# Logits by way of DRAM: more places for the scratch, weight loads in pieces, and a new order of the copies, the exps and the chain steps

## The chip, the cores and the metric

One Trainium2 chip, all 8 of its cores. Each core computes its own 4 of the 32 batch rows; the cores exchange nothing. The metric is device time in microseconds (us) of the slowest core, the median of several runs.

## The reference

One pre-norm transformer layer on x of shape (32, 256, 128). Attention has 16 heads of width 8 and clipped relative positions on the keys and on the values; the feed-forward layer has 8 experts, all computed, of which each token weighs its best two:

```
x = x + attn(layernorm(x));  x = x + ffn(layernorm(x))
dist  = clip(k - q, -64, 64) + 64
score = q.k / sqrt(8) + q.rel_emb_k[dist];  p = softmax(score)
ctx   = p.v + p.rel_emb_v[dist];            attn = ctx @ W_out + b_out
ffn   = sum over 8 experts of  w_e(token) * (silu(x @ w0_e) * (x @ w1_e)) @ wo_e
```

## The kernel before

A core treats its 4 batches as 8 units of 128 queries, and a unit as 8 **slots** of two heads, 64 slots in all (`NS`). Every engine's program walks the slots two at a time; two slots are called a **pair** here (pair 0 is slots 0 and 1), and there are 32 pairs with attention work. From slot 28 on each pair also carries one expert of the feed-forward layer of an earlier batch; after slot 64 only experts are left. What stands in which pair is written out by hand: the loops at the end of each engine's program give the order inside a pair, and the tables `PRE`, `POST`, `EV_AT`, `CTX_AT` and so on give a slot, relative to the batch, and a half of that slot (0 or 1) to each step of a batch's **chain** (`place`, which makes a half-slot number, `hs`). An engine runs its own program strictly in that order and waits on semaphores.

**The relative-key logits** can't be formed in the order in which they are needed: TensorE (PE) gives them by distance, and the scores want them by key. So they pass through a scratch in DRAM, `lscr`. In pair p, PE makes the logits of pair p+3 (`rel_logits`, into `RB` and an odd bank: `H1`, and from slot 28 on `PT`); VectorE (DVE) copies half of them into `lrow` (`take_logits`, L972), ScalarE (ACT) the other half (L821). SyncE (SP) stores pair p+3's rows (`store_logits`, issued at L306) and then loads pair p+2's skewed rows back into `bias` (`load_bias`, issued at L317). One queue carries all of this and the weight loads. The scratch had two places for each of the two query halves, and the store waits in L304:

```
if q >= 2:
    sp.wait_ge(s_br[(q - 2) % 4], 16 * ((q - 2) // 4 + 1))
```

that is, until the load of pair q-2 has landed. The zero margins of a place (`lscr<-pT`) are written once, two of 256 KB at the start and two behind the first stores.

**A pair on the engines.** PE makes the scores of the pair into `SA` and `SB_` and the logits of pair p+3 (L538, L531), then stacks and hidden layers that are due, then the transposes of the two slots before (`transposes`, L589), with chain steps between them, and at the end of some pairs the products with the relative values (`value_products`, L606) or the context (`context`, L623, L626). All transposes go through one bank, `PT`: the second slot's wait until ACT has copied the first (`take_pT`, L843). The chain steps share one bank, `LX`. DVE adds the bias to the scores and finds the row minimum (`head_logits`, L984, two each for `SA` and `SB_`), and at the end of its pair takes the value rows (`own_rows`, L995). ACT runs the exps of the pair's first slot, then copies the first transposed slot, then the exps of the second slot, then copies the second (L829 and L843 in turn):

```
if slot < NS:
    exps(slot)
chain(2 * slot)
if 2 <= slot < NS + 2:
    take_pT(slot - 2)
```

**The chain of a batch** before its attention is sums, normalise, `rows_T` (L466), `project` (L475), `hi_parts` and `lo_parts`, four stacks (L485, L497 to L500), `values` (L522); behind its attention `CX0`, `CX1` (L731), `CN_T` (L738), `OUT_PROJ` (L745), `NORM2`, `XS` (L753), `GATE` (L760), `GATE_SUM`, `WEIGHTS`. POOL splits the 1 MB of `w0` and of `w1` into a high and a low part (`split`), each loaded by one DMA into tiles that are free until then (`ffn`, `wo_sb`); `wo` follows by one DMA when that is done.

Of the kernel before, what the change touches and what calls it, by code (L numbers as in the profile page):

```python
# [27 lines left out]
R = 64  # L28
# [85 lines left out]
def layer_program(nc, x, w_qkv, small, sel_in, ek_win, pick_in, w0, w1, wo, out):  # L114
    ctx = ExitStack()
    with ctx:
# [89 lines left out]
        lscr = nc.dram_tensor("lscr", [NC, 2, P, 4, PITCH], F32, kind="Internal").ap()  # L206
# [4 lines left out]
        def by_key(c, half):  # L211

            return bass.AP(lscr.tensor, (c * 2 + half) * P * IST + P - 1, [[IST - 1, P], [PITCH, 4], [1, WIN]])
# [13 lines left out]
        s_raw = [sem(f"s_raw{i}") for i in range(2)]  # L227
        s_zero, s_mh, s_bz, s_val0 = sem("s_zero"), sem("s_mh"), sem("s_bz"), sem("s_val0")
        s_lm = [sem(f"s_lm{c}") for c in range(NC)]
# [13 lines left out]
        s_lw = [sem(f"s_lw{i}") for i in range(2)]  # L243
# [41 lines left out]
        def _(sp):  # L285
# [8 lines left out]
            for i in range(2):  # L294
                sp.dma_start(lscr[0, i, :, :, WIN:PITCH], zv).then_inc(s_lm[0], 16)
# [29 lines left out]
            for i in range(2):  # L325
                sp.dma_start(lscr[1, i, :, :, 0:P], zv).then_inc(s_lm[1], 16)

            for slot in range(SLOTS):
# [5 lines left out]
                if slot in W_SLOT:  # L334
                    i = W_SLOT.index(slot)
                    sp.dma_start(raw_w[i].rearrange("p (n h) -> p n h", n=NE), (w0, w1)[i].rearrange("n e h -> e n h")).then_inc(s_raw[i], 16)
                if slot == WO_SLOT:
                    sp.wait_ge(s_part, 16)
                    sp.dma_start(wo_sb[:, :, :, :], wo.rearrange("n (m p) e -> p n m e", p=P)).then_inc(s_wo_in, 16)
# [10 lines left out]
        def _(gp_):  # L350
# [49 lines left out]
            def split(i, quarter):  # L400
# [3 lines left out]
                if quarter == 0:  # L404
                    gp_.wait_ge(s_raw[i], 16)
# [13 lines left out]
            for slot in range(SLOTS):  # L419
# [19 lines left out]
                for i in range(2):  # L439
                    if SPLIT_SLOT[i] <= slot < SPLIT_SLOT[i] + 4:  # L440
                        split(i, slot - SPLIT_SLOT[i])

        @block.tensor
        def _(pe):
# [209 lines left out]
            def output(j):  # L654
# [5 lines left out]
                if j == 0:  # L660
                    pe.wait_ge(s_wo_in, 16)
# [130 lines left out]
        def _(act):  # L792
# [39 lines left out]
            def take_pT(s):  # L832
# [4 lines left out]
                if s == SL:  # L837
# [3 lines left out]
                    act.wait_ge(s_lm[1], 32)  # L841
# [52 lines left out]
            for slot in range(0, SLOTS, 2):  # L894
# [6 lines left out]
                if slot < NS:  # L901
                    exps(slot)
# [330 lines left out]
```

## Time and profile before

| | |
|---|---|
| median of 3 runs | 290.47 us (289.38 to 291.13) |
| the profiled execution | 292.25 us, span 290.4 us on its slowest core (core 1) |
| spans of the 8 cores | 282.1 to 290.4 us |
| PE busy | 232.0 us, 80% of the span |
| DVE, ACT, POOL busy | 177.8, 141.4, 43.3 us |
| DMA | 32.97 MB, 113 GB/s over the span |

The span runs from the first to the last instruction of the slowest core; the profiled execution's time is 1.85 us longer, for what lies around it. Every number of the trace below is of that core. An idle time in brackets is that of the instruction's engine just before it, with the work that ended it.

### The profile page before, as it was taken

How to read it: one execution, taken by the hardware profiler on the slowest of the kernel's cores; microseconds unless marked ns; L12 is line 12 of the kernel's file. 1: busy time of each engine (PE TensorE's matmuls, PEld its weight loads, DVE VectorE, ACT ScalarE, POOL GpSimd, SP SyncE). 2: the span in 40 equal slices, each digit the busy share in tenths (PEclk: the TensorE clock that was granted, in tenths of full speed). 3: DMA queues.
4: the chain of work that ended last, by engine and by line, in shares of the span. 5: the costliest groups of instructions: out<-in, count | busy, mean ns of one | idle time of the engine just before them, and what ended most of it. 6: DMA issues, size and time to landing. Idle time of an engine off the chain costs nothing.

```text
span 290.4 us, 6767 instructions; the slowest of 8 cores (282.1 to 290.4 us)
## 1 busy us (share of the span) xinstructions
PE 232.0 (80%) x2513; PEld 199.3 (69%) x2513; DVE 177.8 (61%) x599; ACT 141.4 (49%) x299; POOL 43.3 (15%) x63
## 2 busy tenths in 40 slices
PE   4751585687676778888799889888988998997995
PEld 1331363577465556778789879687987887897994
DVE  2552442424535565465786889667778955758985
ACT  1233465444645765254666775575675564122220
POOL 6050378630011102000111020000002000002000
PEclk9595555557977955597999999999999999999999
DMA  6637967673367333343334334543655000000000
GB/s 158 213 121 182 226 209 201 211 204 110 111 158 204 112 111 109 108 111 111 109 93 128 110 110 111 131 131 108 160 147 165 0 20 3 2 0 3 20 0 18
DMA packets 42016, 32.97 MB, mean 113 GB/s; under 512 B 1792, under 2 KB 41088, under 8 KB 41856
## 3 DMA queue, kind: packets, MB, share of 16 engines
q1 hardware_dynamic: 41552, 32.01, 39.6%
q10 hardware_dynamic: 432, 0.53, 0.9%
q8 instruction: 20, 0.33, 0.5%
q14 instruction: 12, 0.10, 0.1%
HBM read 18.38 MB, written 14.17 MB: 112 GB/s over the span
## 4 chain that ended last, share of the span: by engine, by line
PE 61%; DVE 15%; issue 9%; DMA 6%; ACT 5%; SPq 1%; POOL 1%; DVEq 0%; ACTq 0%; POOLq 0%
PE gx_b L606 10%; PE pt_b L589 9%; PE gx_b L664 6%; PE gx_b L623 6%; DVE sneg L984 4%; PE h_b L649 4%; DMA bias<-lscr 3%; ACT pT L843 3%; PE sa_b L538 3%; PE h_b L651 3%; PE h_b L650 3%; PE gx_b L626 3%; PE rb_b L664 2%; DMA mown<-ek_win 2%; ACT prob L829 2%
## 5 line engine op out<-in xcount | busy, mean ns | idle before, releaser
L829 ACT ACTIVATE prob<-sneg,nmax 128x256 f32<-128x256 f32 x128 | 57.9, 502 | 21.5 <-DVE nmax L984 21.4
L589 PE MATMUL pt_b<-small_sb,prob 128*128 128x128 f32 x256 | 47.0, 315 | 14.1 <-ACT pT L843 13.9
L984 DVE CUSTOM_DVE_ANT_0 sneg<-sa_b,bias 128x256 f32<-128x256 f32 x64 | 24.5, 420 | 42.1 <-PE sa_b L538 31.7
L589 PEld LDWEIGHTS pt_b<-small_sb,prob 128*128 128x128 f32 x256 | 34.5, 163 | 19.8 <-ACT prob L829 12.6
L843 ACT ACTIVATE pT<-pt_b 128x512 f32<-128x512 f32 x64 | 37.8, 591 | 20.8 <-PE pt_b L589 20.4
L995 DVE TENSOR_TENSOR mown<-gx_b,own 128x1024 f32<-128x1024 f32 x16 | 19.6, 1224 | 29.9 <-PE gx_b L606 29.9
L606 PE MATMUL gx_b<-pT,evt 128*64 128x128 f32 x384 | 32.0, 331 | 3.9 <-ACT pT L843 2.3
L649 PE MATMUL h_b<-xw_hi,w_hi 128*128 128x256 f32 x104 | 34.0, 327 | 0.1
L606 PEld LDWEIGHTS gx_b<-pT,evt 128*64 128x64 f32 x384 | 27.6, 170 | 7.7 <-issue 6.8
L651 PE MATMUL h_b<-xw_hi,w_lo 128*128 128x256 f32 x104 | 29.3, 282 | 0.0
L650 PE MATMUL h_b<-xw_lo,w_hi 128*128 128x256 f32 x104 | 29.2, 281 | 0.0
L664 PE MATMUL gx_b<-wo_sb,ffn 128*128 128x128 f32 x200 | 27.5, 282 | 0.5 <-DVE mown L995 0.4
L538 PE MATMUL sa_b<-qk 32*128 32x256 f32 x64 | 18.6, 372 | 11.1 <-DVE nmax L984 6.9
L664 PEld LDWEIGHTS gx_b<-wo_sb,ffn 128*128 128x128 f32 x200 | 25.2, 197 | 0.9 <-DVE mown L995 0.9
L984 DVE CUSTOM_DVE_ANT_0 sneg<-sb_b,bias 128x256 f32<-128x256 f32 x64 | 24.3, 417 | 0.0
L538 PEld LDWEIGHTS sa_b<-qk 32*128 32x128 f32 x64 | 11.3, 218 | 18.3 <-issue 11.2
L649 PEld LDWEIGHTS h_b<-xw_hi,w_hi 128*128 128x128 f32 x104 | 19.8, 190 | 3.1 <-DVE ffn L1065 0.4
L623 PE MATMUL gx_b<-pT,val 128*32 128x128 f32 x512 | 21.4, 288 | 0.4 <-DVE resid L1083 0.4
L850 ACT ACTIVATE ffn<-h_b 128x512 f32<-128x512 f32 x26 | 15.4, 591 | 10.2 <-PE h_b L651 10.2
L1083 DVE SCALAR_TENSOR_TENSOR resid<-gx_b,wf,resid 128x128 f32<-128x128 f32 x50 | 15.1, 343 | 8.0 <-PE gx_b L664 8.0
L650 PEld LDWEIGHTS h_b<-xw_lo,w_hi 128*128 128x128 f32 x104 | 19.9, 191 | 0.0
L651 PEld LDWEIGHTS h_b<-xw_hi,w_lo 128*128 128x128 f32 x104 | 19.6, 189 | 0.0
(154 smaller groups left out, 467.0 us busy)
## 6 DMA issues: line engine op xcount, KB each, us to landing
lscr<-lrow SPq DMA_DIRECT2D x32, 384.0 KB, 3.3
bias<-lscr SPq DMA_DIRECT2D x32, 384.0 KB, 4.6
lscr<-pT SPq DMA_DIRECT2D x4, 256.0 KB, 5.2
pT<-vscr SPq DMA_DIRECT2D x1, 1024.0 KB, 6.2
ffn<-w SPq DMA_DIRECT2D x1, 1024.0 KB, 10.8
wo_sb<-w SPq DMA_DIRECT2D x1, 1024.0 KB, 8.8
resid<-x SPq DMA_DIRECT2D x4, 128.0 KB, 3.6
out<-resid SPq DMA_DIRECT2D x4, 128.0 KB, 2.8
```

What stands on the lines that cost most here:

```text
L538: return mm(SCORE[s % 2][:, S * i:S * i + S], qk[rows, b % 2, g, 0, P * c:P * c + P], qk[rows, b % 2, g, 1, :], start=True, stop=True)
L589: last = tr(PT[:, S * kc + P * i:S * kc + P * i + P], prob[:, s % 4, i, P * kc:P * kc + P], ident)
L606: last = mm(GX[64 * par:64 * par + 64, P * a:P * a + P], evt[:, c, at, :], pT[:, w % 2, kc, :, 8 * t:8 * t + 8], start=(k == 0), stop=(k = ...
L623: mm(GX[32 * m:32 * m + 32, P * g:P * g + P], val[:, b % 2, kc, 4 * g + m, :], pT[:, w % 2, kc, 4 * g + m, :], start=(kc == 0), stop=False)
L649: mm(o_m, w01_hi[:, i, e, cols], xw_hi[:, b % 2, :], start=True, stop=False)
L650: mm(o_m, w01_hi[:, i, e, cols], xw_lo[:, b % 2, :], start=False, stop=False)
L651: last = mm(o_m, w01_lo[:, i, e, cols], xw_hi[:, b % 2, :], start=False, stop=True)
L664: last = mm(OUTB[k][:, D * c:D * c + D], act_of[j % RING][:, S * m + P * c:S * m + P * c + P], wo_sb[:, e, m, :], start=(m == 0), stop=(m ...
L829: f(prob[:, s % 4, i, :], sneg[:, s % 2, i, :], ACT.Exp, bias=nmax[:, s % 2, i:i + 1], scale=-1.0).then_inc(s_exp, 1)
L843: f(pT[:, w % 2, :, h0:h0 + 5:4, :], PT[:, :].rearrange("p (c h q) -> p c h q", c=NC, h=2), ACT.Copy).then_inc(s_pt, 1)
L984: V.tensor_tensor_reduce(out=sneg[:, s % 2, i, :], in0=SCORE[s % 2][:, S * i:S * i + S], in1=bias[:, q % 4, 2 * (s % 2) + i, col:col + S], ...
L995: V.tensor_tensor(mown[:, 4 * half:4 * half + 4, :, :].rearrange("p a h (e q) -> p (a h) e q", e=2), GX[:, :].rearrange("p (k q) -> p k q" ...
```

## The change

The scratch gets four places for each query half (8 in all), so that a place comes round after 8 pairs and the store waits for a load only from pair 8 on, and then for one of 8 pairs before. Four margins are written at the start and the other four one a pair. `w0`, `w1` and `wo` are loaded in four pieces of 256 KB each, one a pair. On ACT the copy of a transposed slot now stands ahead of the exps. On DVE `own_rows` moves from the end of its pair to the middle of the next, behind the first two `head_logits`. The chain steps move by half a pair or more.

```diff
-PRE = {"SUMS": (-16, 0), "NORM": (-14, 1), "ROWS_T": (-13, 0), "PROJECT": (-12, 0), "HI_LO": (-12, 1),
-       "STACK0": (-8, 0), "STACK1": (-8, 0), "STACK2": (-6, 0), "STACK3": (-4, 0), "VALUES": (-2, 0)}
-POST = {"CX0": (14, 0), "CX1": (22, 0), "CN_T": (23, 0), "OUT_PROJ": (24, 0), "NORM2": (25, 0), "XS": (25, 1),
-        "GATE": (26, 0), "GATE_SUM": (27, 0), "WEIGHTS": (27, 1)}
+PRE = {"SUMS": (-16, 0), "NORM": (-14, 0), "ROWS_T": (-12, 0), "PROJECT": (-11, 0), "HI_LO": (-10, 0),
+       "STACK0": (-8, 0), "STACK1": (-8, 0), "STACK2": (-6, 0), "STACK3": (-4, 0), "VALUES": (-9, 0)}
+POST = {"CX0": (14, 0), "CX1": (22, 0), "CN_T": (23, 0), "OUT_PROJ": (24, 1), "NORM2": (25, 1), "XS": (26, 1),
+        "GATE": (27, 0), "GATE_SUM": (28, 0), "WEIGHTS": (28, 1)}
...
-W_SLOT = (1, 4)
-SPLIT_SLOT = (5, 10)
-WO_SLOT = 16
+W_SLOT = (0, 8)
+SPLIT_SLOT = (4, 12)
+WO_SLOT = 18
...
-        lscr = nc.dram_tensor("lscr", [NC, 2, P, 4, PITCH], F32, kind="Internal").ap()
+        lscr = nc.dram_tensor("lscr", [NC, 4, P, 4, PITCH], F32, kind="Internal").ap()
...
-                if q >= 2:
-                    sp.wait_ge(s_br[(q - 2) % 4], 16 * ((q - 2) // 4 + 1))
+                if q >= 8:
+                    sp.wait_ge(s_br[q % 4], 16 * (q // 4 - 1))
...
+                if slot in (0, 2, 4, 6):
+                    margin(1, slot // 2)
+                for i in range(2):
+                    k = (slot - W_SLOT[i]) // 2
+                    if slot % 2 == 0 and 0 <= k < 4:
+                        sp.dma_start(raw_w[i][:, 512 * k:512 * k + 512].rearrange("p (n h) -> p n h", n=2),
+                                     (w0, w1)[i].rearrange("n e h -> e n h")[:, 2 * k:2 * k + 2, :]
+                                     ).then_inc(s_raw[4 * i + k], 16)
...
@@ scalar @@
-                if slot < NS:
-                    exps(slot)
                 if slot == CONST_SLOT:
...
                 if 2 <= slot < NS + 2:
                     take_pT(slot - 2)
+                if slot < NS:
+                    exps(slot)
...
-                if slot < NS:
-                    exps(slot + 1)
                 chain(2 * slot + 2)
                 if 2 <= slot < NS + 2:
                     take_pT(slot - 1)
+                if slot < NS:
+                    exps(slot + 1)
@@ vector @@
                 if slot < NS:
                     head_logits(slot)
+                for half in EV.get(slot - 1, []):
+                    own_rows(*half)
                 if slot + LEAD < NS:
                     take_logits(slot + LEAD)
...
-                for half in EV.get(slot + 1, []):
-                    own_rows(*half)
```

How the instructions stand. First SP's queue from the first load of the logits on. Before:

```order
L317 DMA bias<-lscr 128x4x192 [waits s_lm0,s_bz,s_lw0]
L317 DMA bias<-lscr 128x4x192 [waits s_lw1]
L306 DMA lscr<-lrow 512x1x192 [waits s_br0,s_la,s_ld]
L324 DMA resid<-x 128x2x128
L326 DMA lscr<-pT 512x1x128 x2
L306 DMA lscr<-lrow 512x1x192 [waits s_br1,s_la,s_ld]
L317 DMA bias<-lscr 128x4x192 [waits s_lw0]
L336 DMA ffn<-w 128x8x256
L306 DMA lscr<-lrow 512x1x192 [waits s_br2,s_la,s_ld]
```

and now:

```order
L324 DMA bias<-lscr 128x4x192 [waits s_lm0_0,s_bz,s_lw0]
L324 DMA bias<-lscr 128x4x192 [waits s_lw1]
L313 DMA lscr<-lrow 512x1x192 [waits s_la,s_ld]
L331 DMA resid<-x 128x2x128
L313 DMA lscr<-lrow 512x1x192 [waits s_la,s_ld]
L324 DMA bias<-lscr 128x4x192 [waits s_lm0_1,s_lw2]
L299 DMA lscr<-pT 512x1x128
L343 DMA ffn<-w 128x2x256
L313 DMA lscr<-lrow 512x1x192 [waits s_la,s_ld]
L324 DMA bias<-lscr 128x4x192 [waits s_lw3]
```

`s_br` counts loads that have landed, `s_lw` stores, `s_lm` margins. The store's wait for a load is gone from these rows, and a margin and a quarter of `w0` stand behind each load.

ACT, one pair of the stretch without experts. Before:

```order
L821 ACTIVATE lrow<-h_b 128x384 [waits s_lw1,s_l_ps1]
L829 ACTIVATE prob<-sneg,nmax 128x256 [waits s_ttr,s_pt_ps]
L829 ACTIVATE prob<-sneg,nmax 128x256 [waits s_ttr]
L843 ACTIVATE pT<-pt_b 128x2x2x128 [waits s_pt_ps]
L829 ACTIVATE prob<-sneg,nmax 128x256 [waits s_ttr,s_pt_ps]
```

and now:

```order
L834 ACTIVATE lrow<-h_b 128x384 [waits s_lw3,s_l_ps1]
L823 ACTIVATE qk_hi<-qk 128x512 [waits s_stk_ps2,s_stk_ps3,s_stk_ps1,s_lo,s_stk_ps0,s_qk32]
L858 ACTIVATE pT<-pt_b 128x2x2x128 [waits s_pt_ps]
L842 ACTIVATE prob<-sneg,nmax 128x256 [waits s_ttr,s_pt_ps]
L842 ACTIVATE prob<-sneg,nmax 128x256 [waits s_ttr]
```

`s_ttr` counts DVE's `head_logits`, `s_pt_ps` PE's transposes. The copy (`pT`) no longer stands behind the exps (`prob`), so it no longer waits for DVE's work of the pair.

PE, the steps of batch 0's chain in pairs 12 and 13. Before:

```order
L500 MATMUL gx_b<-qk_lo,sel 128x256
L745 MATMUL lx_b<-small_sb,xs 128x128 x2
L589 MATMUL pt_b<-small_sb,prob 128x128 x8
L753 MATMUL lx_b<-small_sb,cn 128x128 x2
L606 MATMUL gx_b<-pT,evt 64x128 x8
...
L486 MATMUL lx_b<-qk_lo,sel 128x256
L760 MATMUL lx_b<-small_sb,xs 128x8 x2
L589 MATMUL pt_b<-small_sb,prob 128x128 x8
```

and now:

```order
L513 MATMUL gx_b<-qk_lo,sel 128x256
L602 MATMUL pt_b<-small_sb,prob 128x128 x4
L758 MATMUL lx_b<-small_sb,xs 128x128 x2
L602 MATMUL pt_b<-small_sb,prob 128x128 x4
L619 MATMUL gx_b<-pT,evt 64x128 x8
...
L499 MATMUL lx_b<-qk_lo,sel 128x256
L602 MATMUL pt_b<-small_sb,prob 128x128 x4
L766 MATMUL lx_b<-small_sb,cn 128x128 x2
L773 MATMUL lx_b<-small_sb,xs 128x8 x2
L602 MATMUL pt_b<-small_sb,prob 128x128 x4
```

The output projection (L745, now L758) leaves its place right behind the stacks and comes between the two slots' transposes; `XS` (L753, now L766) moves from the end of pair 12 to pair 13, and `GATE` (L760, now L773) stands right behind it.

## Rows read from the trace of the kernel before

**Rows 1.** Windows by stage: length, busy (instructions) of each engine, clock, DMA.

```profile
25.90:66.20 40.30, 26.83 (x166) 20.56 (x167) 17.04 (x67) 21.00 (x45) 21.35 (x22) 0.51 0.75 207
66.20:124.00 57.80, 42.94 (x463) 34.91 (x462) 28.77 (x117) 30.31 (x67) 4.60 (x7) 0.73 0.46 128
124.00:240.00 116.00, 105.21 (x1363) 95.19 (x1363) 87.97 (x307) 71.88 (x156) 6.26 (x10) 0.99 0.40 109
```

**Rows 2.** SyncE's own waits over the span: total, times, longest.

```profile
SPq L304 <- DMA bias<-lscr: 63.7, 15, 5.6
```

**Rows 3.** Timeline of SyncE in pairs 2 and 3 (L306 stores, L317 loads): start, us.

```profile
36.80 0.61 SPq L317 DMA_DIRECT2D bias<-lscr  x1
43.08 0.52 SPq L306 DMA_DIRECT2D lscr<-lrow  x1
43.70 0.55 SPq L317 DMA_DIRECT2D bias<-lscr  x1
```

**Rows 4.** Timelines of DVE, ACT and PE in pair 4.

```profile
50.47 0.42 DVE L984 CUSTOM_DVE_ANT_0 sneg<-sa_b,bias 128x256 f32<-128x256 f32 x1 [5.41 <-issue]
...
51.30 0.91 ACT L829 ACTIVATE prob<-sneg,nmax 128x256 f32<-128x256 f32 x2 [2.83 <-DVE nmax L984]
52.12 0.57 ACT L843 ACTIVATE pT<-pt_b 128x512 f32<-128x512 f32 x1
...
52.84 1.09 PE L589 MATMUL pt_b<-small_sb,prob 128*128 128x128 f32 x4 [3.95 <-ACT pT L843]
```

**Rows 5.** Timeline of PE in pairs 1 to 3.

```profile
32.31 1.22 PE L714 MATMUL lx_b<-small_sb,pT 128*128 128x128 f32 x4 [2.16 <-ACT pT L905]
34.83 0.66 PE L466 MATMUL lx_b<-small_sb,xn 128*128 128x128 f32 x2 [1.30 <-DVE xn L942]
...
37.00 2.08 PE L475 MATMUL lx_b<-xnT,wqkv_sb 128*128 128x256 f32 x4
...
40.71 1.09 PE L589 MATMUL pt_b<-small_sb,prob 128*128 128x128 f32 x4 [0.78 <-ACT pT L843]
...
45.18 1.09 PE L589 MATMUL pt_b<-small_sb,prob 128*128 128x128 f32 x4 [1.51 <-ACT pT L843]
```

**Rows 6.** DMA issues on the page: KB each, us to landing; and one window.

```profile
lscr<-lrow SPq DMA_DIRECT2D x32, 384.0 KB, 3.3
bias<-lscr SPq DMA_DIRECT2D x32, 384.0 KB, 4.6
lscr<-pT SPq DMA_DIRECT2D x4, 256.0 KB, 5.2
...
ffn<-w SPq DMA_DIRECT2D x1, 1024.0 KB, 10.8
```

**Rows 7.** Window of the stretch in which the first weights are loaded.

```profile
30.00:40.00 10.00, 6.47 (x27) 4.64 (x26) 6.35 (x27) 4.80 (x12) 5.45 (x5) 0.50 0.99 246
```

**Rows 8.** Timeline of PE in pairs 6 to 13.

```profile
68.20 0.63 PE L589 MATMUL pt_b<-small_sb,prob 128*128 128x128 f32 x4 [1.52 <-ACT pT L843]
...
81.07 0.63 PE L589 MATMUL pt_b<-small_sb,prob 128*128 128x128 f32 x4 [1.12 <-ACT pT L843]
...
89.83 0.66 PE L466 MATMUL lx_b<-small_sb,xn 128*128 128x128 f32 x2 [2.74 <-DVE xn L942]
...
106.15 1.23 PE L745 MATMUL lx_b<-small_sb,xs 128*128 128x128 f32 x4 [0.68 <-ACT qk L814]
...
115.35 1.02 PE L760 MATMUL lx_b<-small_sb,xs 128*128 128x8 f32 x4 [0.69 <-ACT qk L814]
```

**Rows 9.** Waits over the span: total, times, longest.

```profile
PE lx_b L753 <- DVE cn L1029: 4.2, 4, 1.5
PE lx_b L731 <- DVE val L962: 3.6, 3, 1.7
```

**Rows 10.** The page's groups: DVE's own value rows, duration and idle before.

```profile
L995 DVE TENSOR_TENSOR mown<-gx_b,own 128x1024 f32<-128x1024 f32 x16 | 19.6, 1224 | 29.9 <-PE gx_b L606 29.9
```

**Rows 11.** Timeline of ACT in pair 20, with experts: the logits' copy.

```profile
164.64 0.49 ACT L821 ACTIVATE lrow<-pt_b 128x384 f32<-128x384 f32 x1 [0.75 <-PE pt_b L531]
```

More of the change, by code:

```diff
@@ L204, in odd_bank, with by_key @@
             return H1 if s + 2 <= FFN_SLOT else PT
-        lscr = nc.dram_tensor("lscr", [NC, 2, P, 4, PITCH], F32, kind="Internal").ap()
+        lscr = nc.dram_tensor("lscr", [NC, 4, P, 4, PITCH], F32, kind="Internal").ap()
         IST = 4 * PITCH
         vscr = nc.dram_tensor("vscr", [3 * P, HD], F32, kind="Internal").ap()
-        def by_key(c, half):
-            return bass.AP(lscr.tensor, (c * 2 + half) * P * IST + P - 1, [[IST - 1, P], [PITCH, 4], [1, WIN]])
+        def by_key(c, i):
+            return bass.AP(lscr.tensor, (c * 4 + i) * P * IST + P - 1, [[IST - 1, P], [PITCH, 4], [1, WIN]])
         def value_windows():
@@ L226, in layer_program @@
         s_part, s_wo_in = sem("s_part"), sem("s_wo_in")
-        s_raw = [sem(f"s_raw{i}") for i in range(2)]
+        s_raw = [sem(f"s_raw{i}") for i in range(8)]
         s_zero, s_mh, s_bz, s_val0 = sem("s_zero"), sem("s_mh"), sem("s_bz"), sem("s_val0")
-        s_lm = [sem(f"s_lm{c}") for c in range(NC)]
+        s_lm = [[sem(f"s_lm{c}_{i}") for i in range(2)] for c in range(NC)]
         s_vscr, s_sign, s_eighth, s_own, s_rsel = (sem(n) for n in ("s_vscr", "s_sign", "s_eighth", "s_own",
@@ L242, in layer_program @@
         s_ld, s_la = sem("s_ld"), sem("s_la")
-        s_lw = [sem(f"s_lw{i}") for i in range(2)]
+        s_lw = [sem(f"s_lw{i}") for i in range(4)]
         s_br = [sem(f"s_br{i}") for i in range(4)]
@@ L293, in _, with margin @@
             sp.wait_ge(s_zero, 1)
-            for i in range(2):
-                sp.dma_start(lscr[0, i, :, :, WIN:PITCH], zv).then_inc(s_lm[0], 16)
+            def margin(c, k):
+                cols = (slice(WIN, PITCH), slice(0, P))[c]
+                sp.dma_start(lscr[c, k, :, :, cols], zv).then_inc(s_lm[c][k // 2], 16)
+            for k in range(4):
+                margin(0, k)
             sp.wait_ge(s_vscr, 48)
@@ L324, in _ @@
             sp.dma_start(resid[:, 1, :, :], x_v[1]).then_inc(s_x[1], 16)
-            for i in range(2):
-                sp.dma_start(lscr[1, i, :, :, 0:P], zv).then_inc(s_lm[1], 16)
             for slot in range(SLOTS):
@@ L333, in _ @@
                     load_bias(x_ // 2 - 1)
[L334 to L339, printed above, removed]
+                if slot in (0, 2, 4, 6):
[6 more added lines that the diff above has]
+                                     ).then_inc(s_raw[4 * i + k], 16)
+                k = (slot - WO_SLOT) // 2
+                if slot % 2 == 0 and 0 <= k < 4:
+                    if k == 0:
+                        sp.wait_ge(s_part, 16)
+                    sp.dma_start(wo_sb[:, 2 * k:2 * k + 2, :, :],
+                                 wo.rearrange("n (m p) e -> p n m e", p=P)[:, 2 * k:2 * k + 2, :, :]
+                                 ).then_inc(s_wo_in, 16)
                 if slot == 8:
@@ L403, in split @@
                 raw = raw_w[i]
-                if quarter == 0:
-                    gp_.wait_ge(s_raw[i], 16)
+                gp_.wait_ge(s_raw[4 * i + quarter], 16)
                 gp_.tensor_copy(w_hi[:, cols], raw[:, cols]).then_inc(s_part, 1)
@@ L439, in _ @@
                 for i in range(2):
-                    if SPLIT_SLOT[i] <= slot < SPLIT_SLOT[i] + 4:
-                        split(i, slot - SPLIT_SLOT[i])
+                    k = (slot - SPLIT_SLOT[i]) // 2
+                    if slot % 2 == 0 and 0 <= k < 4:
+                        split(i, k)
         @block.tensor
@@ L660, in output @@
                 if j == 0:
-                    pe.wait_ge(s_wo_in, 16)
+                    pe.wait_ge(s_wo_in, 64)
                 for c in range(NC):
@@ L840, in take_pT @@
                     act.wait_ge(s_far_ps, 2)
-                    act.wait_ge(s_lm[1], 32)
+                    for c in range(NC):
+                        for i in range(2):
+                            act.wait_ge(s_lm[c][i], 32)
                 h0 = heads_of(n)[0]
@@ L970, in take_logits @@
                 if q >= 3:
[L971 removed]
+                    dve.wait_ge(s_lw[(q - 3) % 4], 16 * ((q - 3) // 4 + 1))
                 V.tensor_copy(lrow[:, q % 3, 0:2, :],
```

13 lines of the change are left out of this document (6 added, 7 removed).

## The prediction

> **What bounds the kernel now.** I read the stages first [rows 1]: windows that begin where DVE starts pair 0 (25.9 us), pair 6 (66.2) and pair 14 (124.0, the first with an expert), up to 240. The reader is to see three different limits. From 25.9 to 66.2 PE is busy 26.83 of 40.30 us and its clock is at the lower level, 1.2 GHz (0.51), nearly throughout, while the DMA engines are at 0.75: six pairs take 6.7 us each. From 66.2 to 124.0 DMA is at 0.46, no engine is full (PE 42.94 of 57.80), the clock is mixed (0.73), and eight pairs take 7.2 us each. From 124.0 on PE is busy 105.21 of 116.00 us at the full clock: there PE is the bound, and little can be won.
>
> Then SyncE's waits and its timeline [rows 2, 3]: a store waits for the landing of a load 15 times, 63.7 us in all. Most of that delays nobody. In the early pairs it does: load 3 is issued at 36.80, behind store 4; store 5 waits for load 3 to land and is issued at 43.08; load 4 stands behind it in the queue, at 43.70. So loads follow one another like links of a chain, 6.9 us apart. What that does to the engines is in pair 4 [rows 4]: DVE sits idle for 5.41 us until the bias is there at 50.47, ACT's exps wait 2.83 for DVE, the copy of a transposed slot stands behind them in ACT's program (52.12), and so PE, which needs that copy to reuse the bank, stands still for 3.95 us. A late load thus stops PE by way of the order on ACT.
>
> Last, PE's own waits [rows 5, 8, 9], since what the early lateness costs, and what the middle stage loses, must show there: every one is named with what ended it, and most are a chain step that asks for the bank `LX` or for an input that another engine has only just begun.
>
> **The change, term by term.** The sum is against the profiled execution, 292.25 us (span 290.4 and 1.85 around it), which is 1.78 above the median of the runs; I take the gain from the one and subtract it from the other.
>
> *Early pairs, 25.9 to 66.2.* With the new places no store waits for a load here, so a load is issued once the logits of its pair and of the next are stored: about 2 us into the pair two before its own (DVE's first two operations and its copy, then two issues of about 0.55 each [rows 3, 4]). It lands 4.6 us after that [rows 6], or some 7 in traffic, and two pairs of over 5 us cover it. Then PE's waits go as follows. The 3.95 [rows 4] shrinks to a bank turn, the copy alone: 0.78 [rows 5], so -3.17. The 1.51 likewise, -0.73. The wait of 2.16 for the constant `farT` [rows 5] was behind exps of 0.91; the copy now comes first, and I leave 0.6 of it: -1.56. The 1.30 of `rows_T` goes, as that step is one pair later: -1.30. `project`, 2.08 long, now stands between two transposes and covers one turn: -0.78. Together -7.54. Against it: `values` moves into pair 3, two small matmuls like the 1.23 of L745 [rows 8] of which a turn hides 0.78, +0.45; the first load shares the queue with a store and x that used to come behind it, which I price at +0.5 (the bounds are 0, as the load still leads the queue, and 1.6, the 384 KB of the store at the 246 GB/s of [rows 7]); and margins and weights beside the round trip, another +0.5. I take **-6.0**, with -9 and 0 as ends.
>
> Does DMA allow it? A pair now moves a store and a load of 384 KB, a margin of 256 KB and a weight piece of 256 KB [rows 6]: 1.31 MB, at the 246 GB/s which the engines gave at a share of 0.99 [rows 7] 5.3 us. PE's part of a pair in this stage, six pairs in 40.3-6.0, is 5.7. That fits by 0.4 us, no more, and only pairs 0 to 3 have both; from pair 4 the margin is gone (4.3 us). The Trainium skill ("DMA: Bandwidth & Descriptors", Bandwidth) has a rule against this edit: batch transfers to 1 MiB or more, since each pays a fixed part of about 2 us; by it the twelve pieces in place of three transfers would cost 9 times 2, an estimate of 18 us of DMA time, and this term would be near nothing. The trace tells against it as long as transfers overlap: the whole of `w0` took 10.8 us beside other traffic [rows 6], and the queue still moved 246 GB/s with transfers of 384 and 256 KB in it [rows 7].
>
> *Pairs 6 to 13, 66.2 to 124.0.* Here nothing waits for DMA. Of PE's waits I strike: 1.52 and 1.12 for a copy behind exps, down to 0.78 each, -1.08 [rows 8]; 2.74 of `rows_T`, of which some 0.5 may stay, -2.2; 0.68 and 0.69, `OUT_PROJ` and `GATE` behind a stack in `LX`, -1.37; the 1.7 of L731 behind `values` [rows 9], down to 0.3, -1.4; one of the four L753 waits, for which I take 0.4, below their mean of 1.05 [rows 9]. That is -6.5. New waits: `GATE` now stands right behind `XS` on PE, and ACT copies `XS` only after a copy of 0.57 and exps of 0.91 [rows 4], so PE waits about 1.5 where a turn of 0.78 was due anyway, +0.7; and `CN_T` falls in one half-slot with the `values` of the batch two on, so DVE must empty `LX` between them, +0.5. I take **-5.3**. A gain from the clock isn't in it.
>
> *Experts, from 124.0.* What is left of L731, 3.6-1.7, and of L753, 4.2-0.4 [rows 9], is 5.7 us of PE time. PE is busy nine tenths, so a wait removed is nearly time won; but DVE, busy 87.97 of 116 [rows 1], is late next, and the exps now end later on ACT and `tanh` behind them. I take six tenths, **-3.4**, the tail's longest wait (1.5) included.
>
> *At nothing:* `own_rows`, 1.22 us sixteen times [rows 10], changes places with two `head_logits`; the scores come earlier and the logits' copy later by as much, and the copy has a pair to spare. SP's extra issues, about 0.6 each, lie in its waits; without those the queue would hold back loads. POOL splits a quarter a pair and is busy 4.60 of 57.80 [rows 1]; its parts are due at slot 28.
>
> Sum: -6.0-5.3-3.4 = -14.7. So 290.47-14.7 = **275.8 us** (277.5 for a profiled execution).
>
> **The rivals.** *A: DMA stays the bound of the early pairs.* If the queue gives not 246 but the 207 GB/s of that stage [rows 1], 1.31 MB take 6.3 us, pairs 0 to 3 take 25.3, and DVE reaches pair 4 no earlier than now (50.47-25.9 = 24.6). For it: the margin of 0.4 us above. Against: the 246. The first term goes: 281.8. The skill's rule on batching, above, would make this one come true.
>
> *B: the clock rises too.* From 66.2 to 124.0 a mean of 0.73 means that 54% of the time, 31 us, is at 1.2 GHz; PE is busy three quarters of it, and at 2.4 GHz that work takes half: 11.5 us at most. For it: PE gets denser, and from 124 on, where it is dense, the clock is at 0.99. Against: the early stage stays idle often enough. With three quarters of it, 267.
>
> *C: slower, by the exps.* An exp pair of 0.91 [rows 4] now stands behind the copy, at the end of ACT's pair, and ahead of the next pair's copy of the logits, which in the expert pairs empties the very bank that PE transposes into. If PE waited that long in each of the 18 pairs, 16.4 us would be added, and the result is 292.2. The point that decides: ACT's idle time before that copy, 0.75 in a pair with nothing behind its transposes [rows 11]. That is 0.16 short, and only one pair in four is of that kind, so I expect under 1 us.
>
> *D: no change.* The waits struck from PE's list return at its next step, because one bank for transposes and one for the chain still serialise: 289 to 292.
>
> **How the numbers follow.** The forecast, 272 to 280, has 0.55; A 0.16; B 0.16; D 0.06; C 0.07. Half a per cent is about what a measurement can tell (the runs spread by 0.3% on either side). Faster by over 0.5%, below 289.0: 0.86. Same 0.07, slower 0.07. For the range I take A with its first pairs slowed further, and most of B, and leave out C, D and the low end of B, about 0.19: 266 to 287.
>
> **What would show it.** Right: no wait of SP for a load in the early pairs; DVE starts pair 4 near 45 and pair 6 near 60; PE's waits for the copy at 0.8 or below; L731 and L753 without waits; no clock change needed. Wrong: loads landing over 8 us after issue in pairs 1 to 4 (A); PE waiting in the expert pairs for ACT's copy of the logits (C); or a stretch from pair 6 to 13 still 55 us or more long (D).

## The result and the profile after

The changed kernel takes **276.99 us** (median of four runs, 275.79 to 279.76) where the kernel before takes 290.54: a ratio of 0.955 with an interval of 0.947 to 0.963. In some executions the cores of one die lag behind the other's: such executions are in none of the times and ratios given here, and the table below takes the other die's four cores for E4, E6 and E12. The profiled execution took 277.6 us. First the page after, with its span and TensorE's share:

```profile
span 275.8 us, 6781 instructions; the slowest of 8 cores (267.9 to 275.8 us)
PE 226.1 (82%) x2513; PEld 195.0 (71%) x2513; DVE 181.3 (66%) x599; ACT 140.0 (51%) x299; POOL 43.4 (16%) x63
```

The windows by stage, cut where DVE starts pairs 0, 6 and 14 (so pair 6, forecast near 60, starts at 56.35), as in [rows 1] (length, busy of PE, weight load, DVE, ACT, POOL, clock, DMA share, GB/s):

```profile
25.46:56.35 30.89, 23.25 (x166) 18.80 (x167) 18.14 (x66) 20.13 (x44) 15.96 (x16) 0.61 0.92 252
56.35:105.91 49.56, 40.05 (x465) 32.70 (x465) 27.31 (x108) 30.01 (x65) 10.21 (x14) 0.75 0.63 169
105.91:221.65 115.74, 102.57 (x1335) 91.77 (x1334) 88.78 (x303) 69.35 (x152) 6.24 (x10) 0.99 0.40 110
```

Against [rows 1] the first stage is 9.4 us shorter and the second 8.2 (the third ended at a round time there and ends at pair 31 here, so its lengths don't compare). But each is one core of eight, and the cores of one execution differ by 8 us. For what follows I therefore took the same three stages in every core's trace, from TensorE's first score product (L538, now L551) of pairs 1, 6, 14 and 31, and its idle time in each, that is the time with neither a matmul nor a weight load; the table holds means over the cores. Busy time is length less idle; the clock is the mean granted, 1.00 for 2.4 GHz and 0.50 for 1.2 GHz. E1 to E12 are the experiments below.

```
           pairs 1-5          pairs 6-13         pairs 14-30
           long idle clock    long idle clock    long  idle clock
before     35.8 11.2 0.55     55.9 14.6 0.77     112.1 10.2 0.99
after      28.1  6.0 0.65     46.1  9.6 0.87     115.3 13.0 0.99
E1         28.1  6.1 0.68     45.0  9.8 0.90     112.7 11.5 0.99
E2         29.9  6.3 0.62     47.9 10.7 0.85     114.0 12.2 0.99
E3         30.2  5.6 0.54     55.5 14.2 0.75     114.4 12.7 1.00
E4         29.7  6.8 0.63     45.5  9.4 0.87     115.0 12.9 0.99
E5         28.4  6.4 0.67     45.1  9.8 0.89     111.2 10.9 0.99
E6         26.3  5.5 0.82     42.5  7.3 0.97     115.4 12.9 0.99
E7         31.0  8.2 0.66     46.1  9.5 0.86     115.2 12.9 0.99
E8         25.8  5.2 0.82     53.2 11.2 0.83     114.7 12.7 1.00
E9         25.0  5.1 0.84     41.4  7.1 1.00     110.5 10.3 1.00
E10        33.1  9.0 0.56     54.8 14.8 0.80     111.4 10.1 1.00
E11        33.9  9.7 0.59     52.7 12.8 0.80     110.3 10.4 1.00
E12        30.5  6.5 0.60     50.2 13.1 0.87     109.9 10.1 1.00
```

So the early pairs gave 7.7 us and the middle 9.8, more than was forecast, and the expert pairs, which were to give 3.4, *cost* 3.2. That is the question of most experiments below. What the table leaves out changed little: the mean core reaches pair 1 0.6 us later than before (27.4 against 26.7) and takes 0.4 longer from pair 31 to its end.

**Early pairs.** SyncE's waits, then its timeline in pairs 1 to 3, then pair 4 on DVE, ACT and PE:

```profile
SPq L311 <- ACT lrow L834: 85.8, 22, 6.4
...
SPq L313 <- DVE lrow L987: 32.3, 27, 3.6
...
SPq L323 <- DMA lscr<-pT: 7.0, 2, 3.6
```

```profile
31.98 0.57 SPq L299 DMA_DIRECT2D lscr<-pT  x1
...
34.77 0.53 SPq L313 DMA_DIRECT2D lscr<-lrow  x1
38.80 0.36 SPq L324 DMA_DIRECT2D bias<-lscr  x1
...
40.90 0.52 SPq L313 DMA_DIRECT2D lscr<-lrow  x1
41.52 0.65 SPq L324 DMA_DIRECT2D bias<-lscr  x1
```

```profile
43.48 0.42 DVE L999 CUSTOM_DVE_ANT_0 sneg<-sa_b,bias 128x256 f32<-128x256 f32 x1 [3.15 <-DMA bias<-lscr]
...
42.95 0.60 ACT L858 ACTIVATE pT<-pt_b 128x512 f32<-128x512 f32 x1
44.00 0.91 ACT L842 ACTIVATE prob<-sneg,nmax 128x256 f32<-128x256 f32 x2 [0.44 <-DVE nmax L999]
...
43.70 1.09 PE L602 MATMUL pt_b<-small_sb,prob 128*128 128x128 f32 x4 [1.36 <-ACT pT L858]
```

The store's wait for a load [rows 2] is gone: a store now waits for the logits that it stores. DVE starts pair 4 at 43.48, 7.0 us earlier than in [rows 4], though again on the arrival of the bias, whose load went out at 38.80. ACT's copy, now ahead of the exps, begins 0.5 us before DVE has that bias, so that PE waits 1.36 where it waited 3.95. That is the mechanism forecast, though 0.78 was to be left. The last line of SyncE's waits is new: the load of pair 4 could have followed the store of 34.77, but it needs the second half's margins, of which the later was issued at 31.98, and stood 3.5 us until that landed. It happens twice, for pairs 4 and 6.

**The waits that were to go, and those that came.** TensorE's own, over the span:

```profile
PE pt_b L602 <- ACT pT L858: 7.3, 9, 1.4
...
PE gx_b L619 <- ACT pT L858: 4.7, 6, 0.8
PE gx_b L677 <- DVE mown L1010: 4.0, 8, 0.6
...
PE gx_b L636 <- DVE resid L1098: 2.2, 2, 1.6
PE lx_b L773 <- ACT xs L899: 1.5, 2, 1.3
PE lx_b L751 <- DVE val L977: 1.5, 2, 1.0
PE lx_b L766 <- DVE cn L1044: 1.4, 1, 1.4
```

and of the kernel before, the same waits:

```profile
PE pt_b L589 <- ACT pT L843: 13.9, 11, 3.9
...
PE gx_b L606 <- ACT pT L843: 2.3, 3, 0.8
...
PE gx_b L623 <- DVE resid L1083: 0.4, 1, 0.4
PE gx_b L664 <- DVE mown L995: 0.4, 1, 0.4
```

The waits for the copy of a transposed slot (L602) went from 13.9 us to 7.3. L766 (L753 before) has one wait left of four, and L731 (now L744) none for `val`: [rows 9] is struck, as forecast. The two new waits named ahead are there: L773 (`GATE`) for `XS`, and L751 (`CN_T`) for `LX` behind `values`. Not named ahead were three that grew: L619, the products with the relative values (L606 before), from 2.3 to 4.7; `L677` (L664 before), the experts' output product, from 0.4 to 4.0; and L636, the context (L623 before), from 0.4 to 2.2. Pair 22 shows how the last two come about (DVE, then PE, in order of time within each):

```profile
161.43 1.22 DVE L1010 TENSOR_TENSOR mown<-gx_b,own 128x1024 f32<-128x1024 f32 x1
...
164.31 0.17 DVE L1062 TENSOR_SCALAR gs<-ge 128x2 f32<-128x2 f32 x1
...
165.89 0.17 DVE L1076 TENSOR_TENSOR wf<-wa,wb 128x16 f32<-128x16 f32 x1
165.99 0.61 DVE L1098 SCALAR_TENSOR_TENSOR resid<-gx_b,wf,resid 128x128 f32<-128x128 f32 x2
...
162.71 1.16 PE L677 MATMUL gx_b<-wo_sb,ffn 128*128 128x128 f32 x8 [0.21 <-DVE mown L1010]
...
166.65 0.64 PE L636 MATMUL gx_b<-pT,val 128*32 128x128 f32 x16 [1.64 <-DVE resid L1098]
```

`own_rows` reads `GX`, the bank in which the value products of the pair before were gathered. Moved from the end of its pair to the middle of the next, it keeps the bank until 162.65, and the output product, which accumulates in that same bank, starts at 162.71. PE has this idle in seven of the 17 expert pairs of the table; what it costs is in E1. The context needs the bank as well, once DVE has added the output product to `resid` (L1098). Ahead of that now stands the chain's step `WEIGHTS` (164.31 to 166.06), which the new table moved from the end of pair 21 into pair 22. With the old tables (E3) the wait for `resid` ahead of L636 isn't there and that of L619 is 2.3 again, so both came with the tables.

### The profile page after: what moved, and what is told of

Its sections match the earlier page's. It is cut to its first block, busy times and chain, and to the rows that moved or that the text cites. A ratio compares the mean times of both kernels' runs of the same rounds, so it can differ in the third digit from the quotient of the medians.

```text
span 275.8 us, 6781 instructions; the slowest of 8 cores (267.9 to 275.8 us)
## 1 busy us (share of the span) xinstructions
PE 226.1 (82%) x2513; PEld 195.0 (71%) x2513; DVE 181.3 (66%) x599; ACT 140.0 (51%) x299; POOL 43.4 (16%) x63
## 4 chain that ended last, share of the span: by engine, by line
PE 64%; DVE 13%; DMA 11%; ACT 6%; issue 5%; SPq 0%; DVEq 0%; ACTq 0%
PE gx_b L619 11%; PE pt_b L602 9%; PE gx_b L677 7%; PE gx_b L636 6%; PE h_b L662 4%; PE sa_b L551 4%; DMA bias<-lscr 3%; DVE mown L1010 3%; PE h_b L664 3%; PE h_b L663 3%; ACT pT L858 3%; DMA lscr<-lrow 3%; PE gx_b L639 3%; DMA lscr<-pT 2%; PE rb_b L677 2%
## 5 line engine op out<-in xcount | busy, mean ns | idle before, releaser
L858 ACT ACTIVATE pT<-pt_b 128x512 f32<-128x512 f32 x64 | 38.2, 597 | 41.7 <-PE pt_b L602 41.3
L602 PE MATMUL pt_b<-small_sb,prob 128*128 128x128 f32 x256 | 45.4, 307 | 7.4 <-ACT pT L858 7.3
L602 PEld LDWEIGHTS pt_b<-small_sb,prob 128*128 128x128 f32 x256 | 33.2, 158 | 11.5 <-issue 9.2
L619 PE MATMUL gx_b<-pT,evt 128*64 128x128 f32 x384 | 30.9, 322 | 6.1 <-ACT pT L858 4.7
L619 PEld LDWEIGHTS gx_b<-pT,evt 128*64 128x64 f32 x384 | 26.6, 165 | 10.0 <-issue 8.4
L677 PE MATMUL gx_b<-wo_sb,ffn 128*128 128x128 f32 x200 | 27.7, 282 | 4.0 <-DVE mown L1010 4.0
L664 PE MATMUL h_b<-xw_hi,w_lo 128*128 128x256 f32 x104 | 29.5, 284 | 0.0
L677 PEld LDWEIGHTS gx_b<-wo_sb,ffn 128*128 128x128 f32 x200 | 24.7, 194 | 6.1 <-DVE mown L1010 6.1
L551 PE MATMUL sa_b<-qk 32*128 32x256 f32 x64 | 18.1, 367 | 11.4 <-DVE nmax L999 7.1
L551 PEld LDWEIGHTS sa_b<-qk 32*128 32x128 f32 x64 | 11.0, 214 | 18.3 <-issue 10.8
L636 PE MATMUL gx_b<-pT,val 128*32 128x128 f32 x512 | 20.0, 274 | 2.2 <-DVE resid L1098 2.2
L664 PEld LDWEIGHTS h_b<-xw_hi,w_lo 128*128 128x128 f32 x104 | 19.8, 191 | 0.0
L1098 DVE SCALAR_TENSOR_TENSOR resid<-gx_b,wf,resid 128x128 f32<-128x128 f32 x50 | 15.1, 344 | 6.6 <-PE gx_b L677 6.1
```

Source lines behind the costliest of these rows:

```text
L551: return mm(SCORE[s % 2][:, S * i:S * i + S], qk[rows, b % 2, g, 0, P * c:P * c + P], qk[rows, b % 2, g, 1, :], start=True, stop=True)
L602: last = tr(PT[:, S * kc + P * i:S * kc + P * i + P], prob[:, s % 4, i, P * kc:P * kc + P], ident)
L619: last = mm(GX[64 * par:64 * par + 64, P * a:P * a + P], evt[:, c, at, :], pT[:, w % 2, kc, :, 8 * t:8 * t + 8], start=(k == 0), stop=(k = ...
L636: mm(GX[32 * m:32 * m + 32, P * g:P * g + P], val[:, b % 2, kc, 4 * g + m, :], pT[:, w % 2, kc, 4 * g + m, :], start=(kc == 0), stop=False)
L664: last = mm(o_m, w01_lo[:, i, e, cols], xw_hi[:, b % 2, :], start=False, stop=True)
L677: last = mm(OUTB[k][:, D * c:D * c + D], act_of[j % RING][:, S * m + P * c:S * m + P * c + P], wo_sb[:, e, m, :], start=(m == 0), stop=(m ...
```

## Experiments

**E1: own rows back at the end of the pair.** The rest of the change stays.

```diff
@@ vector @@
-                for half in EV.get(slot - 1, []):
-                    own_rows(*half)
                 if slot + LEAD < NS:
...
                 chain(2 * slot + 3)
+                for half in EV.get(slot + 1, []):
+                    own_rows(*half)
```

> The changed kernel with one part undone: DVE takes the own value rows at the end of their pair again. The stretch from pair 14 to pair 31 got longer with the change, 112.1 to 115.3 us as a mean of the cores. Theory O (own rows): in the middle of the next pair they hold the bank GX longer, and PE waits for it with the expert's output product (3.6 us in 7 waits) and with the context. Then this kernel's stretch is 108 to 111 us, the stretch from pair 6 to 14 is 1 to 2 us longer than the changed kernel's 46.1, and the time is 272 to 275. Theory X (exps): ACT's exps behind the copies make tanh late, and what follows; then the expert stretch stays at 115 and the time is 277 to 279. Theory S (steps): the chain steps moved into other pairs made those longer; then it stays at 115 too.

Two runs, 275.2 and 274.95, ratio to before 0.953 (0.945 to 0.962): by the whole time no different from the changed kernel, so the stage has to tell. The waits of PE on core 3, whose clock was 1.00 in the expert pairs, from pair 14 to 30:

```profile
PE gx_b L619 <- ACT pT L858: 3.1, 4, 0.8
PE sa_b L551 <- ACT pT L858: 3.1, 4, 0.8
PE gx_b L636 <- DVE resid L1098: 2.7, 2, 1.7
PE lx_b L751 <- DVE val L977: 1.0, 1, 1.0
```

and the same stretch of the changed kernel on core 2, also at 1.00:

```profile
PE gx_b L677 <- DVE mown L1010: 3.5, 7, 0.6
PE sa_b L551 <- ACT pT L858: 3.1, 4, 0.8
PE gx_b L619 <- ACT pT L858: 3.1, 4, 0.8
```

L677 is gone from the list. On the cores at full clock the stage takes 110.5 us here and 114.1 in the changed kernel, 3.6 less; the seven waits made up 3.5. The early pairs don't change and the middle gains 1.1.

**E2: exps ahead of the copy again on ACT.**

```diff
@@ scalar @@
+                if slot < NS:
+                    exps(slot)
                 if slot == CONST_SLOT:
...
                     take_pT(slot - 2)
-                if slot < NS:
-                    exps(slot)
                 chain(2 * slot + 1)
+                if slot < NS:
+                    exps(slot + 1)
                 chain(2 * slot + 2)
...
                     take_pT(slot - 1)
-                if slot < NS:
-                    exps(slot + 1)
```

> The changed kernel with ACT's old order: exps ahead of the copy of a transposed slot. Theory X: the expert stretch (115.3) falls to 111 or 112. Theories O and S: it stays within 1 us. All: the early stretch from pair 1 to 6 (28.1) gets 1 to 3 us longer and the one from 6 to 14 (46.1) 2 to 4, as PE waits for exps again; so 279 to 283 under O or S, 276 to 279 under X.

277.32 us (277.21 to 280.38), ratio 0.964 (0.956 to 0.971): by time no different from the changed kernel, yet each stage moved. The early and middle pairs take 1.8 us longer each, the experts 1.3 less. On the one core at full clock throughout the experts take 113.3, 0.8 less than 114.1. The new order is worth having as long as there is no expert, and costs a little from then on.

**E3: the chain's old tables** (`PRE` and `POST` as before, the rest of the change kept).

```diff
-PRE = {"SUMS": (-16, 0), "NORM": (-14, 0), "ROWS_T": (-12, 0), ...
+PRE = {"SUMS": (-16, 0), "NORM": (-14, 1), "ROWS_T": (-13, 0), ...
...
-        "GATE": (27, 0), "GATE_SUM": (28, 0), "WEIGHTS": (28, 1)}
+        "GATE": (26, 0), "GATE_SUM": (27, 0), "WEIGHTS": (27, 1)}
```

> The changed kernel with the two old tables of chain steps. If the tables bring what the prediction put down for them, the stretch from pair 6 to 14 (46.1) gets 4 to 6 us longer and the early one (28.1) 1 to 2. Theory S: the expert stretch (115.3) falls to 111 or 112, and the time is 278 to 280. Theories O and X: the expert stretch stays or rises by 1 to 4, as the waits of L731 and L753 come back, and the time is 282 to 287.

286.36 us (284.82 to 287.02), ratio 0.992 (0.985 to 0.998). The middle is as long as before, 55.5 us at 0.75. Its waits on PE over the span are those of [rows 8, 9] under new line numbers:

```profile
PE lx_b L479 <- DVE xn L957: 7.2, 3, 3.2
...
PE lx_b L766 <- DVE cn L1044: 5.1, 4, 1.5
PE lx_b L744 <- DVE val L977: 3.7, 3, 1.7
```

Without the tables the middle gives nothing, though all the rest of the change is there. The early pairs lose 2.1, and not to waits: idle is 5.6 against 6.0, the clock 0.54 against 0.65.

**E4: the store waits again for the load of two before**, with four places.

```diff
-                if q >= 8:
-                    sp.wait_ge(s_br[q % 4], 16 * (q // 4 - 1))
+                if q >= 2:
+                    sp.wait_ge(s_br[(q - 2) % 4], 16 * ((q - 2) // 4 + 1))
```

> The changed kernel, but a store of the logits waits again for the load of two pairs before; nothing else is undone. If the scratch's places are what the early stretch gained by, it goes from 28.1 us towards the 35.8 of before, to 33 or more, and the time rises by 4 to 8 us, to 281 to 285. If the order on ACT alone made PE independent of late loads, the stretch stays below 31 and the time below 280.

One run, 278.67; no interval. The wait is back on SyncE (core 0),

```profile
SPq L311 <- DMA bias<-lscr: 64.4, 20, 4.8
...
SPq L323 <- DMA lscr<-pT: 0.6, 1, 0.6
```

as long in sum as in [rows 2], and yet the early pairs take only 1.6 us more and the others nothing. Most of the stores that wait for a load delay nobody. But the 1.6 is not the whole price of the wait: the loads' wait for the margins, 6.8 us on this core of the changed kernel, is down to 0.6 here, so one wait has in part taken the place of the other.

**E7: `w0` and `w1` whole**, one DMA of 1 MB each, at pairs 0 and 4; POOL's split waits for the one landing.

```diff
-                    if slot % 2 == 0 and 0 <= k < 4:
-                        sp.dma_start(raw_w[i][:, 512 * k:512 * k + 512]...
+                    if slot % 2 == 0 and k == 0:
+                        sp.dma_start(raw_w[i].rearrange("p (n h) -> p n h", n=NE),
+                                     (w0, w1)[i].rearrange("n e h -> e n h")).then_inc(s_raw[4 * i], 16)
```

> The changed kernel, but w0 and w1 are each loaded by one DMA of 1 MB, at pairs 0 and 4, where it has four of 256 KB one a pair. If the pieces spared the early round trips, loads of the logits land 2 us later in pairs 1, 2 and 5, the stretch from pair 1 to 6 goes from 28.1 to 30 or more, and the time to 278 to 281. If a 1 MB transfer costs less in all than its pieces (the rule on batching), the stretch gets shorter, to 27, and the time is 275 or 276.

282.04 us (281.19 to 282.71), ratio 0.972 (0.965 to 0.979): some 5 us over the changed kernel. On the mean core the early pairs take 2.9 us more, and the other stages nothing. The DMA issues of this kernel,

```profile
lscr<-lrow SPq DMA_DIRECT2D x32, 384.0 KB, 3.7
bias<-lscr SPq DMA_DIRECT2D x32, 384.0 KB, 4.8
...
ffn<-w SPq DMA_DIRECT2D x1, 1024.0 KB, 8.9
```

and of the changed one:

```profile
bias<-lscr SPq DMA_DIRECT2D x32, 384.0 KB, 4.6
...
ffn<-w SPq DMA_DIRECT2D x4, 256.0 KB, 6.3
```

Four pieces of 6.3 us are together longer than one of 8.9. To that extent the Trainium skill's rule ("DMA: Bandwidth & Descriptors", Bandwidth), to batch transfers to 1 MiB, agrees with the trace. But the kernel waits for the bias, not for the weights: the load of pair 3, the first behind `w0` in the queue, takes 7.6 to 10.8 us to land on the eight cores here and 5.3 to 6.9 in the changed kernel. The kernel with six transfers fewer is the slower one; here the measurement decides for the pieces.

**E10 and E11: one half of the change alone.** E10 is the kernel before with the four places and spread margins (whole `w0`, `w1`; old tables, order on ACT and own rows); E11 is the kernel before with the new tables (whole loads and the store's wait kept, and the four places with spread margins there too). Neither is quite one part alone: in both `w1` is loaded at pair 4, where the kernel before loads it at pair 2, POOL splits in the changed kernel's pairs, and `wo` comes in four pieces. What these do by themselves was not run. E10's edit to the kernel before:

```diff
-        lscr = nc.dram_tensor("lscr", [NC, 2, P, 4, PITCH], F32, kind="Internal").ap()
+        lscr = nc.dram_tensor("lscr", [NC, 4, P, 4, PITCH], F32, kind="Internal").ap()
...
-                if q >= 2:
-                    sp.wait_ge(s_br[(q - 2) % 4], 16 * ((q - 2) // 4 + 1))
+                if q >= 8:
+                    sp.wait_ge(s_br[q % 4], 16 * (q // 4 - 1))
```

> The kernel before with one part of the change: the four places and their margins; tables, exps, own rows and whole weight loads as before. Put back alone in the changed kernel, the store's wait cost the stretch from pair 1 to 6 2.4 us, and whole loads 2.9. If the scratch is worth that by itself, the stretch goes from 35.8 to about 33 and the time to 287 or 288. If late loads were the first limit of the early stretch and the rest only followed from them, it goes to 31 and the time to 285 or less. If the other limits (PE's waits, whole loads) hold it, it stays above 34.5, and the time is that of before.

> The kernel before with the new tables of chain steps as its only part of the change, but for the weights' split in quarters at slots 4 and 12; the four places are there but the store waits as before. Undone alone, the tables cost the stretch from pair 6 to 14 9.4 us. If they bring it by themselves, that stretch goes from 55.9 to 47 or 48 and the time to 280 to 282. If they only bring it together with the copies ahead of the exps, it stays above 51 and the time above 284.

E10: 287.03 us (286.25 to 288.15), ratio 0.988 (0.983 to 0.994); the early pairs give 2.7, the middle 1.1. E11: 284.51 us (282.27 to 284.93), ratio 0.978 (0.971 to 0.986); early 1.9, middle 3.2, and in the experts at full clock 109.8 against 110.7 before. So the tables give a third of the middle's 9.8 without the rest. They need a second edit beside them.

**E12: which second edit.** The changed kernel with both moves put back, own rows (E1) and exps (E2).

> The changed kernel with both the exps and the own value rows put back as before, everywhere; tables, places and loads in pieces stay. Each put back alone left the stretch from pair 6 to 14 at 47.9 us (exps) and 45.0 (own rows), where the changed kernel has 46.1, and the tables alone in the kernel before left it at 52.7. Theory R (redundant): own rows ahead of the pair's first two operations make the exps late, and late exps hold the copy and with it PE; either edit takes that wait away, so only putting both back shows it. Then the stretch is 51 to 53 us and the time 279 to 282. Theory N: the two have nothing to do with each other, and what held the tables alone at 52.7 were late loads; then the stretch is 47 or 48, the expert stretch 111, and the time 274 to 276.

281.43 us (280.51 to 281.55), ratio 0.967 (0.963 to 0.972). The middle takes 50.2, where E1 alone takes 45.0 and E2 alone 47.9: nearly the 51 to 53 of theory R. The wait that comes back, on core 0, over the span:

```profile
PE pt_b L602 <- ACT pT L858: 11.0, 9, 2.7
```

against 6.4 and at most 1.4 on the same core of the changed kernel (10.0 to 11.0 against 6.4 to 7.3 on cores 0 to 3). E1 and E2 show that one of the two moves is enough against most of it. ACT's order takes the copy out from behind exps that wait for DVE. How the other move does it isn't shown: that DVE begins its next pair earlier is what one would expect, but in the middle the exps wait 3.0 us for DVE in E2, where own rows are moved, and 2.0 in E12, where they aren't (means of the cores). The gains don't add, so undoing either alone looks cheap.

**E5: own rows at the end, and exps first only from the first expert on** (`late = slot < FFN_SLOT` chooses ACT's place for them).

> The changed kernel with two parts undone where they cost: own value rows at the end of their pair in the whole kernel, and from slot 28 on ACT's old order (exps first), the new one before that. The two runs before gave 2.6 us (own rows) and 1.3 (exps) of the expert stretch back. If those add up, it goes from 115.3 to 111.4 and the time is 272 to 274. If they overlap (PE waits for the later of the two), it stays at 112.5 and the time is that of the first run, 275.

272.37 us (271.35 to 273.45), ratio 0.941 (0.934 to 0.947): the early and middle gains of the changed kernel are kept, and the experts take 111.2, less than before the change. At full clock they take 109.85, which is what E11 takes too, so the two moves are the whole of the experts' loss. Undoing it is worth 4.6 us of the changed kernel's time.

**E6 and E8: is the middle's surplus the clock?** Two products of zeros a pair (26 in all, into the bank `H0`, where nothing reads them), behind the first transposes of pairs 1 to 13: E6 with the changed kernel, E8 with E3's old tables. They add nothing to the result.

```diff
+                if 2 <= slot < FFN_SLOT:
+                    pe.wait_ge(s_bz, 2)
+                    for _ in range(2):
+                        mm(H0[:, :], bias[:, 0, 0, 0:R].bitcast(BF16), bias[:, 0, :, 0:R].bitcast(BF16),
+                           start=True, stop=True)
                 chain(2 * slot + 1)
```

> The changed kernel with 26 more matmuls: in pairs 1 to 13, behind the first slot's transposes, where PE waits for the copy of the bank anyway, two products of zeros into a bank that is free until slot 28. They add nothing to the result. If the clock is worth time in these stretches, its mean goes from 0.65 and 0.87 (pairs 1 to 6, 6 to 14) to 0.85 and above 0.95, and the stretches from 28.1 and 46.1 us to 25 and 44; the time is 272 to 274. If what is left there is waiting, the stretches keep their length or grow by the matmuls' own time, at most 13 pairs x 0.4 us, and the time is 277 to 281.

> The kernel with the old tables (286.4 us; 55.5 us from pair 6 to 14 at a mean clock of 0.75) with the 26 products of zeros added. If about half of what the tables brought there was the clock, its mean goes above 0.9 and the stretch to 50 or 51 us, the time to 280 or 281. If it was PE's waits alone and the clock a by-product, the stretch stays above 54 though the clock rises.

E6: 271.19 us (269.57 to 271.72), ratio 0.932 (0.925 to 0.939). More work on PE, and 5.8 us less than the changed kernel. E8: 281.78 us (278.56 to 282.48), ratio 0.967 (0.960 to 0.975), 4.6 below E3. But E8's middle is 53.2 at a clock of 0.83, which the changed kernel does in 46.1 at 0.87: the clock alone can't stand for the tables.

**E9: E5 and E6 together.**

> The run with own rows and exps put back (272.4 us) and the 26 products of zeros in one kernel. The products changed the stretches up to pair 14 (28.1 and 46.1 to 26.1 and 43.4), the other two parts the expert stretch (115.3 to 111.2). If these are different places, they add up: 26, 43 and 111 us, and the time is 266 to 268. If the two share a limit, 270 or more.

One run, 265.72; no interval. The kernel before took 290.40 beside it: some 25 us less, and 11 less than the changed kernel. The window of the middle pairs on core 1:

```profile
51.35:92.18 40.83, 33.68 (x482) 25.99 (x480) 27.09 (x107) 29.65 (x65) 12.06 (x15) 1.00 0.80 220
```

This is the fastest kernel of the study; it still computes the whole reference.

## Why the prediction came out as it did

The total was close, 276.99 against 275.8, and the profiled execution 277.6 against 277.5. It was close because errors cancelled: by the table, 1.7 and 4.5 us too little gain early and in the middle, and 6.6 us too much in the experts.

*Early pairs, -6.0: right in mechanism, mis-sized.* They gave 7.7. Of that, idle time fell by 5.2 (11.2 to 6.0), near the 6.0, and PE's busy time for the same work by 2.5, as the clock went from 0.55 to 0.65, which was in no term. What carried it was also weighted otherwise than forecast: undone with the rest in place, the store's wait, told as the chain's cause, costs 1.6 (E4), the whole loads 2.9 (E7), the exps' old order 1.8 (E2), the old tables 2.1 (E3). Put into the kernel before, the places gave 2.7, with `w1` later as well (E10); so what the wait alone was worth is known only roughly. Rival A didn't come: no load of the early pairs took over 6.9 us to land on this core, and the queue moved 252 GB/s. The "margins and weights beside the round trip", +0.5, were taken for traffic only. They are a wait as well: two loads held for 3.5 us each, and DVE still sits idle for 3.15 us on the bias of pair 4. What it costs is open, as a kernel in which each load waits for its own margin alone wasn't tried.

*Pairs 6 to 13, -5.3: the waits right, the clock missing.* Idle time fell by 5.0 (14.6 to 9.6). The other 4.8 of the 9.8 is PE's busy time, 41.3 to 36.5, at 0.77 and 0.87. Rival B named this at up to 11.5 us and I gave it a chance of 0.16 as an alternative; it came beside the forecast, in part, not in its place. That a chance of one case hides a share of another was the slip. That PE waits at most 0.8 for the copy did not hold either: nine waits over the span, up to 1.4.

*Experts, -3.4: the step that failed.* The waits named went (on core 2 of the kernel before, L753's 2.3 and L731's 2.0 in these pairs), but without the two moves that was worth 0.9 us at full clock (E11's 109.8 against 110.7). Nor is that idle time: the table has 10.2 before and 10.4 in E11, and one `values` of 0.6 us left the stage, from pair 15 to pair 11. What was struck came back at other steps, as rival D had it for the whole kernel. The "DVE ... is late next" of the prediction had no place and too small a price. The place is `resid`, which holds `GX` before the contexts, behind the moved `WEIGHTS`: L636 waits 2.7 for it (E1), where L623 waited 0.4 before in one core's whole span. The other is L619, whose waits for the copy went from 1.6 to 3.1 in these pairs. And the line "*At nothing:* `own_rows`" was wrong. I looked at the scores and the logits' copy that change places with it on DVE, not at who next needs the bank it *reads*. That was PE's output product, and it cost 3.6 us (E1). The exps at the end of ACT's pair, rival C's edit, cost 0.8 there (E2), a twentieth of that rival's 16.4, and not in the way that it gave: PE's waits for ACT's copy of the logits don't appear in its list.

*At nothing, POOL and SP's extra issues:* no wait of PE, DVE or ACT that names POOL is new among the first three stages, and the issues of 0.5 to 1.1 us lie mostly within SyncE's waits; after the wait for the margin it issues without a break from 38.80 to 44.30.

What stays open, besides the margins: how the 4.8 and 2.5 us of clock come about edit by edit. E3 shows that the clock goes with the tables, E6 that it goes with added products; what separates 0.92 on one core from 0.76 on another in the same execution no run here shows. A version without the reuse of `GX` (another bank for the output product) wasn't tried.

## What to carry to other kernels

When an evacuation is moved later, price it by the next user of the bank that it reads, not by the reader of what it writes. When a wait on a queue is long, look at what stands in the queue ahead of what it waits for: with the rest of the change in place, cutting the megabyte in pieces was worth 2.9 us and removing the wait 1.6. Undo two edits together before you call either cheap: E1 and E2 each left the middle at 45 to 48 us, and E12 at 50. And where a stage runs at a mixed clock, forecast it twice, as waits and as busy time, since here a gain in the first brought one in the second along.

## What the runs showed of the hardware

The granted clock differs from core to core in one and the same execution. Pairs 6 to 13 of the changed kernel on core 1 and on core 0, each from its own scores:

```profile
53.95:104.50 50.55, 40.17 (x465) 32.72 (x464) 27.35 (x107) 29.99 (x65) 10.82 (x14) 0.76 0.62 169
```

```profile
54.94:99.15 44.21, 34.06 (x464) 27.61 (x462) 27.17 (x107) 29.76 (x65) 11.74 (x15) 0.92 0.74 197
```

The work of PE is the same, its busy time 40.17 us at 0.76 and 34.06 at 0.92, 6.1 less. The time of the kernel is that of its slowest core, so the spread costs too: the span of the cores runs from 267.9 to 275.8 us. And 26 products of zeros, which TensorE had room for between its transposes, raise the means of the early and middle pairs from 0.65 and 0.87 to 0.82 and 0.97 and shorten them by 1.8 and 3.6 us (E6); with E5's edits beside them pairs 6 to 13 stay at 2.4 GHz nearly throughout (1.00, E9).
